# Weighted hidden activations of the gradient sums: made on VectorE in place of GpSimd

### Which function is being tuned?

```python
def chunk_loss(ws, k, lrc, v):
    pred = _mem_mlp(ws, k)                      # silu(k @ w0) @ w1
    return jnp.sum(jnp.mean((pred - v) ** 2, axis=-1) * lrc)
grads = jax.vmap(jax.grad(chunk_loss), in_axes=(None, 0, 0, 0))(mem_ws, flat(keys), ..., flat(values))
surprise = -grads
momentum = _assoc_scan(gm, surprise)
updates = _assoc_scan(gd, momentum)
w0 = mem_w0 + updates[0]
w1 = mem_w1 + updates[1]
x = jnp.einsum('bhncd,bhnde->bhnce', q, w0)
vals = jnp.einsum('bhncd,bhnde->bhnce', jax.nn.silu(x), w1)
```

### Which lines change?

GpSimd's `weighted(a1_w, ...)` of steps 0 to 7 is dropped, and VectorE makes the same two products with the same operands in a function of its own, `weighted_hidden`. In steps 1 to 7 it stands right behind the output gradient; in step 0 it stands behind the slope of step 1. ScalarE and TensorE wait for VectorE's semaphore in place of GpSimd's. GpSimd keeps the weighted keys of steps 0 and 1.

```diff
--- before.py
+++ after.py
@@ -234,8 +234,9 @@
             sem("act_" + n) for n in ("q", "a1T", "a1", "th", "k", "dpT", "ax", "sq", "vT", "mid"))
         dve_dp, dve_dh1, dve_t, dve_ss, dve_vn, dve_vlow, dve_res, dve_m, dve_u, dve_mid, dve_mv = (
             sem("dve_" + n) for n in ("dp", "dh1", "t", "ss", "vn", "vlow", "res", "m", "u", "mid", "mv"))
-        pool_cur, pool_kw, pool_aw, pool_W, pool_s, pool_ln, eps_added = (sem("pool_" + n) for n in ("cur", "kw", "aw", "W", "s", "ln", "eps"))
+        pool_cur, pool_kw, pool_W, pool_s, pool_ln, eps_added = (sem("pool_" + n) for n in ("cur", "kw", "W", "s", "ln", "eps"))
         dve_ve = sem("dve_ve")
+        dve_aw = sem("dve_aw")
 
         fw_q, turn_pe, turn_act = sem("fw_q"), sem("turn_pe"), sem("turn_act")
         f_x, f_xq, f_down, f_y, f_bn, f_out = (sem("f_" + n) for n in ("x", "xq", "down", "y", "bn", "out"))
@@ -445,13 +446,6 @@
                 if n < EARLY:
                     pool.wait_ge(act_k, n + 1)
                     weighted(kk_w[n % 3], kk[n % 2][:, :], n, pool_kw)
-                if n == 1:
-
-                    pool.wait_ge(v_low, HG * KD)
-                if n >= 2:
-                    pool.wait_ge(pe_sums, n - 1)
-                weighted(a1_w[n % 2], a1[n % 2][:, :], n, pool_aw)
-
             pool.wait_ge(pe_sums, N0)
             pool.wait_ge(lr_set, 3)
             for n in range(N0, STEPS):
@@ -564,7 +558,7 @@
             def silu(n):
                 act.wait_ge(pe_h1, n + 1)
                 if 2 <= n <= N0 + 1:
-                    act.wait_ge(pool_aw, 2 * (n - 1))
+                    act.wait_ge(dve_aw, 2 * (n - 1))
                 nc.scalar.activation(a1[n % 2][:, :], b_h1[:, :], ACT.Silu).then_inc(act_a1, 1)
                 if n > 0:
                     act.wait_ge(dve_t, n)
@@ -1058,11 +1052,24 @@
                 nc.vector.scalar_tensor_tensor(out=dst[:, :], in0=dsl[:, :], scalar=2.0, in1=b_mix[:, :],
                                                op0=ALU.add, op1=ALU.mult).then_inc(dve_dh1, 1)
 
+            def weighted_hidden(n):
+                i, hg = tile_of(n), group_of(n)
+                dve.wait_ge(act_a1, n + 1)
+                if n == 1:
+
+                    dve.wait_ge(v_low, HG * KD)
+                if n >= 2:
+                    dve.wait_ge(pe_sums, n - 1)
+                for s in range(2):
+                    w = tw_v[:, i, s, hg * HPG:(hg + 1) * HPG, None].broadcast_to([P, HPG, DH])
+                    nc.vector.tensor_tensor(heads(a1_w[n % 2][:, s, :]), heads(a1[n % 2][:, :]), w, ALU.mult).then_inc(dve_aw, 1)
+
             for n in range(N0):
                 if n == PRE + 1:
                     updates_forward(0)
                 if n > 0:
                     output_gradient(n)
+                    weighted_hidden(n)
                 if n == 1:
 
                     dve.wait_ge(sums_pe, 2 * CPT)
@@ -1077,6 +1084,7 @@
                 hidden_gradient(n)
                 slope_part(n + 1)
                 if n == 0:
+                    weighted_hidden(0)
                     dve.wait_ge(logits_pe, 2)
                     nc.vector.tensor_copy(lrg_v[:, PRE:T, 0, :], logits_v[:, PRE:T, 2, :])
                     nc.vector.tensor_copy(lrg_v[:, PRE:T, 1, :], own_logits.rearrange("p (t h) -> p t h", t=OWN)).then_inc(logits_out, 1)
@@ -1333,7 +1341,7 @@
                         pe.wait_ge(dve_mid, 2)
                     left, right = kk_w[n % 3], dh1_w[n % 2]
                 else:
-                    pe.wait_ge(pool_aw, 2 * n + 2)
+                    pe.wait_ge(dve_aw, 2 * n + 2)
                     left, right = a1_w[n % 2], dp[n % 2]
                 for h in range(HPG):
                     hs = slice(h * DH, (h + 1) * DH)
```

### What does the profiler show before the change?

The page is one execution under the profiler, slowest core; times in us unless marked ns, Lnnn a source line. Parts: engine busy times, 40 slices in busy tenths (PEclk is TensorE's granted clock), DMA queues, the critical chain, the costliest instruction groups (busy, mean ns, idle before and its releaser), DMA issues.

```text
span 288.3 us, 5439 instructions; the slowest of 8 cores (286.1 to 288.3 us)
## 1 busy us (share of the span) xinstructions
PE 273.1 (95%) x2035; PEld 237.9 (83%) x2035; DVE 231.2 (80%) x518; ACT 127.4 (44%) x322; POOL 107.8 (37%) x135
## 2 busy tenths in 40 slices
PE   5999989999999999989999999999999999997993
PEld 5897969999989899877989889998889896774662
DVE  0648998797768784798979989798965979899985
ACT  2575454854582450625253342616334242525430
POOL 3182765155145020133534526174341526320112
PEclk9999999999999999999999999999999999999999
DMA  6899420000000000000000000000000000000002
GB/s 150 180 297 271 169 72 1 2 0 2 0 0 2 0 1 2 1 2 0 2 0 2 1 2 0 2 0 2 1 2 0 2 2 0 0 5 0 0 0 73
DMA packets 8249, 9.03 MB, mean 31 GB/s; under 512 B 1888, under 2 KB 6688, under 8 KB 8224
## 3 DMA queue, kind: packets, MB, share of 16 engines
q1 hardware_dynamic: 8224, 8.69, 10.8%
HBM read 8.17 MB, written 0.52 MB: 30 GB/s over the span
## 4 chain that ended last, share of the span: by engine, by line
PE 69%; DVE 19%; issue 5%; ACT 3%; DMA 2%; POOL 1%; POOLq 0%; SPq 0%; DVEq 0%; ACTq 0%
PE bank L1279 18%; PE bank L1342 9%; PE bank L1306 5%; PE bank L1363 5%; PE bank L1410 5%; PE bank L1318 4%; PE bank L1312 4%; PE bank L1375 4%; PE bank L1426 3%; PE bank L1398 3%; PE bank L1384 3%; PE bank L1355 2%; DMA W<-L_attn_w_kv 2%; DVE U L1038 1%; PE bank L1241 1%
## 5 line engine op out<-in xcount | busy, mean ns | idle before, releaser
L434 POOL TENSOR_TENSOR W<-U,w 128x512 f32<-128x512 f32 x32 | 41.3, 1290 | 29.6 <-DVE U L1038 29.5
L1038 DVE SCALAR_TENSOR_TENSOR U<-U,gates,mom 128x256 f32<-128x256 f32 x64 | 31.4, 531 | 0.0
L1025 DVE SCALAR_TENSOR_TENSOR mom<-mom,gates,bank 128x256 f32<-128x256 f32 x64 | 27.6, 472 | 1.2 <-PE bank L1410 1.2
L1279 PE MATMUL bank<-wkv_high,cur_high 128*128 128x512 f32 x64 | 28.0, 437 | 0.5 <-DVE cur_low L821 0.4
L416 POOL TENSOR_TENSOR vrs<-vss,neghalf 128x4 f32<-128x4 f32 x8 | 8.3, 1042 | 45.3 <-DVE vss L913 45.3
L1279 PE MATMUL bank<-wkv_low,cur_high 128*128 128x512 f32 x64 | 25.3, 395 | 0.0
L1279 PE MATMUL bank<-wkv_high,cur_low 128*128 128x512 f32 x64 | 25.3, 395 | 0.0
L1426 PE MATMUL bank<-wgu,raw_gate 128*128 128x320 f32 (+1 forms) x64 | 20.7, 464 | 0.6 <-ACT raw_gate L601 0.6
L400 POOL CAST cur_high<-yT 128x256 fp32r<-128x256 f32 x11 | 5.9, 541 | 40.4 <-PE bank L1279 28.3
L1312 PE MATMUL bank<-w,turned 128*128 128x128 f32 x128 | 17.3, 278 | 0.0
L1318 PE MATMUL bank<-w1T,turned 128*128 128x128 f32 x128 | 17.3, 278 | 0.0
(11 more groups left out here) (200 smaller groups left out, 721.4 us busy)
## 6 DMA issues: line engine op xcount, KB each, us to landing
W<-L_attn_w_kv SPq DMA_DIRECT2D x2, 512.0 KB, 8.6
mom<-L_attn_w_combine SPq DMA_DIRECT2D x1, 1024.0 KB, 13.2
wq<-L_attn_w_q SPq DMA_DIRECT2D x1, 1024.0 KB, 14.4
raw_down<-L_ffn_w_down SPq DMA_DIRECT2D x1, 704.0 KB, 10.5
raw_gate<-L_ffn_w_gate SPq DMA_DIRECT2D x1, 640.0 KB, 8.9
raw_up<-L_ffn_w_up SPq DMA_DIRECT2D x1, 640.0 KB, 8.4
W<-L_attn_w_kv SPq DMA_DIRECT2D x2, 256.0 KB, 4.2
wgu<-window SPq DMA_DIRECT2D x1, 512.0 KB, 7.6
```

The costliest lines, as they stand in the source:

```text
L434: nc.gpsimd.tensor_tensor(W_v[:, h:h + 2, c, :], u, w01[:, None, :].broadcast_to([P, 2, 2 * DH]), ALU.add).then_inc(pool_W, 1)
L1025: nc.vector.scalar_tensor_tensor(out=mom_v[:, h, :], in0=mom_v[:, h, :], scalar=gates_v[:, h, chunk:chunk + 1], in1=dW_bank[pair][c][:, e ...
L1038: nc.vector.scalar_tensor_tensor(out=u_new, in0=u_old, scalar=gates_v[:, H + h, chunk:chunk + 1], in1=mom_v[:, h, :], op0=ALU.mult, op1=AL ...
L1279: ins = mm(dst[:, :], cur_v[load % 2][x][:, k, :], w[y][:, k, c0:c0 + GW], start=(k == 0 and j == 0), stop=(stop and k == KD - 1 and j == ...
```

### How fast was the old version?

| | before |
|---|---|
| time, median of 3 runs | 290.55 us (290.07 to 290.94) |
| profiled execution, its own time | 290.05 us |
| its span, slowest core | 288.3 us |
| TensorE matmul busy | 273.1 us, 95% |
| VectorE busy | 231.2 us, 80% |
| ScalarE busy | 127.4 us, 44% |
| GpSimd busy | 107.8 us, 37% |
| mean granted TensorE clock of the eight cores | 0.995 to 1.000 |

### Faster or slower?

About level: a run takes 0.43% more time than it did.

The kernel with the change takes 291.67 us (median of 11 runs; the lowest 290.98), against 290.42 us for the kernel before, measured beside it. The ratio is 1.0043, with a 95% interval of 1.0023 to 1.0062: 1.25 us slower, a small loss clear of the noise. In some executions, of the kernel before too, the cores of one die or of both run the whole kernel at a clearly lower clock (312.83 us in one of these 11), and every ratio here leaves those executions out. Timed again later beside the same kernel before, the change came to 291.87 us against 290.03 us, ratio 1.0063 (1.0047 to 1.0079).

What follows compares the result with a forecast made beforehand. TensorE was taken to bound the kernel where the change acts. In the first step, 2.4 us of products less 1.5 regained, less about 0.5, was written as 290.55 + 0.45 = 291.0 us, range 290.1 to 292.1.

Steps and rivals of the forecast that it cites:

- The likeliest case: Whole kernel: time within 0.3% of the kernel before, chance 0.58; slower by over 0.3% had 0.32, faster 0.10.
- The loss: Whole kernel: 0.45 us added to 290.55 us, all of it from the first step.
- The cost of a product on VectorE: Price of a moved product: 0.70 us, half of 1.40 us; about 1.25 us the pair since neighbours overlap.
- The steady steps: Steady gradient steps: TensorE is busy all 10.44 us and VectorE has 2.0 us free, so their length stays.
- VectorE wins time back from GpSimd: First step: GpSimd's 2.93 us pair at 32.64 goes away; VectorE, at half speed during it, regains about 1.5 us.
- The products of step 0: New pair behind the slope, beside GpSimd's weighted keys: 1.2 to 1.4 us for each of most of two, 2.4 together.
- Its last line: End of the sum: 0.9 us later, less about 0.5 us for later steps and slope overlap, written as 290.55 + 0.45.
- the slower case: First step: products and slope fully contended, 1.43 us each, half of 1.5 us regained: 2.86 less 0.75, or 292.6 us.
- what is left is the first step: First step: VectorE carries the path from 31 to 42 us; TensorE then waits 0.85 us for step 1's output gradient.

### Why the time lay in the forecast range, and where the reasoning missed

The forecast was 291.0 us with a range of 290.1 to 292.1; the time is 291.67 us. The range held. The likeliest case was a change within 0.3%; the measured ratio is 1.0043, and its interval begins at 1.0023. The loss was put at 0.45 us and is 1.25 us. One step of the sum failed, and it is the one that makes the result; that the time still fell inside the range is luck, since neither the wait nor the fall of the clock that make the loss was among its terms.

**The main cause.** VectorE's pair of products of step 1 stands ahead of the two small copies that empty the banks of the chunk sums. TensorE's gradient sums, which go into those banks, start 0.66 us later than before after the token weights (13.36 us for 12.70), and TensorE stands still twice in 2.4 us, 0.94 and 0.85 us. On about half of the cores (9 of 16 profiled) its granted clock then drops to 1.2 GHz, the 16 matmuls of the sums take 3.0 to 3.7 us instead of 2.05 us, and the core is 1.5 to 1.6 us later at the end of step 7. The drop is the larger part: with TensorE kept busy through the second wait by eight transposes, and nothing else altered, the kernel took 290.31 us, against 291.87 us for the change and 290.03 us for the kernel before, beside it on one chip. (In an earlier session the kernel with the eight transposes stood 0.94 us above the kernel before, more than the 0.44 us that the traces give for the wait; why is open.) With the copies put ahead of the product, all products still on VectorE, it took 289.32 us, against 289.86 us for the kernel before: no loss is left. With no product moved but those copies put late, it took 292.98 us, against 289.86 us.

**The cost of a product on VectorE** was put at 0.70 us, 1.25 us the pair. Right in size: 0.68 us, 1.27 to 1.28 us the pair. The way there was partly luck. It halved the 1.40 us of two operations of this size, which already contain the overlap of neighbours (one of them alone takes 0.74 us), and then took the overlap off again for the pair; a product happens to be a cheaper operation than those.

**The steady steps** were said to keep their length, since TensorE is busy all through them and VectorE had 2 us free. Right: 10.44 us before and after.

**VectorE wins time back from GpSimd.** Right, and undervalued. In step 0 the low parts of the keys went from 2.97 to 2.19 us for two, the high parts of the values from 1.79 to 0.87 us, the slope from 1.43 to 0.69 us: 2.4 us together, where 1.5 us was put in and something more for the slope. Near 95 us 0.31 us came back, where some 0.1 us was put in. An operation that reads PSUM for one of its inputs, the hidden gradient of step 0, took 0.67 us beside GpSimd's work in the kernel before and 0.67 us without it in the kernel after. The low parts and the slope agree with what the Trainium skill says in "SBUF — State Buffer", section "SBUF: two separate sides": a VectorE operation with two SBUF inputs and a GpSimd operation that reads SBUF exclude each other for a whole instruction. The high parts have one tile as their input and were slower beside GpSimd all the same.

**The products of step 0** were put at 2.4 us, because GpSimd makes its weighted keys at that time, and the path to the output gradient of step 1 at 0.9 us longer. The product term was nearly right, 2.03 us, but what GpSimd did beside the pair was mostly its split of the columns; the weighted keys began only 1.43 us into it. The sum had the wrong sign: that gradient came 0.36 us earlier. Its last line also rounds: 0.9 less 0.5 is 0.4 us, not 0.45, and the slower case, 2.86 less 0.75, is 292.66 us and lies outside the range given.

**The step that failed was "what is left is the first step": that the path leads through VectorE only up to the output gradient of step 1.** The sum of the forecast looked at the output gradient and took what VectorE does behind it as free. In step 1 the pair behind it is not: it stands ahead of the two copies that TensorE waits for, and the sums start 1.51 us behind the start of the transposes in place of 0.49 us, a term of 1.02 us that the forecast did not have. The source shows it before any run, in TensorE's wait for the copies ahead of its first gradient sums; in the trace before no idle time stands there, as the copies stood directly behind the gradient (42.09 us) and were done when the sums began (42.71 us). The loss of 0.45 us that was forecast and the 0.44 us measured on cores with an undisturbed clock agree by chance: different terms make them up.

**The clock was not in the sum at all.** Nothing in the trace before had it below full in that stretch, with one wait of 0.85 us. With the second wait it fell on 4 of 8 cores in one profiled execution and 5 of 8 in another, at 1.5 to 1.6 us each.

### What carries over to other kernels?

Before you put an operation into an engine's program, list everything that stands behind it there and is waited for elsewhere, also the small copies whose only purpose is to free a bank; the operation you add delays them all, and a profile that shows no wait for them before the change is no sign that they have slack. Price a new wait of TensorE not by its own length alone: here a second wait of 0.85 us, close behind one of 0.94 us, brought another 1.6 us on the cores where the clock fell. If the wait can't be removed, a few idle transposes into a free bank are cheap: here the stretch with them was 85.8 us, as on the cores that kept their clock without them, and the kernel was 1.56 us faster beside the change on one chip.

### What did the runs show of the hardware?

- Whether the clock falls varies from core to core under the same instructions, and with how long TensorE stood still. In the profiled executions: one wait of 0.85 us (kernel before), 0 of 8 cores; some 0.94 us alone (copies ahead of the product), 0 of 7; some 0.94 us and the second wait filled with transposes, 0 of 16; 0.94 and 0.85 us in 2.4 us (the change), 9 of 16; 0.85 and 1.20 us (nothing moved, copies late), 6 of 8; 0.45 and 1.47 us, the one core that had them. The Trainium skill, "TensorE: Matmul & The Clock Gate", section "What's actually happening", says that the clock gate looks at the engine's activity over a window that runs freely against the kernel, so that the same program meets it differently from run to run; the split among cores agrees.
- The same page, in "Part 4: PE-mode transpose", says that transposes do not count as activity in the same way as other matmuls. Here, with eight transposes of 128x128 in f32 in the second wait, the clock stayed at 1.00 on all 16 profiled cores, where it fell on 9 of 16 without them, so as a filler for a gap of 0.85 us they served.
- The pair of products of step 0 took 2.03 us on 39 of 40 profiled cores and 2.67 us on one, where GpSimd began its weighted keys 0.8 us earlier: the moment at which GpSimd starts shifted VectorE's path by half a microsecond, and on that core the clock fell although the copies stood ahead of the product.
- Neighbouring cores, in pairs, at times run the last 20 us or so at a granted clock of about 0.81 and end some 2 us late (cores 4 to 7 in the profiled execution of the change, cores 2 and 3 with the copies ahead). In the profiled execution of the kernel before no core did; others of its executions have such pairs by their mean clock of 0.984 to 0.988. What brings it was not looked into.
